# A two-layer graph network on one core: sum buffers, store pieces, the order of the node work, and the layout of the first layer's outputs

## The chip, the cores and the metric

The kernel runs on one core of a Trainium2 chip. The metric is the device time of one execution in microseconds (us), the median of the runs. The engines are PE (TensorE), DVE (VectorE), ACT (ScalarE), POOL (GpSimd) and SP (SyncE, which here only issues DMAs). Each engine takes its own instructions in order, and they meet at semaphores.

## The reference

There are 3125 nodes of 32 features and 53125 edges, sorted by their target node. All is float32.

```python
edge_index = jnp.stack([src, dst])
h = jnp.maximum(_layernorm(x, axis=-1), 0.0)
x = x + _L0_gnn_ref(h, src, dst, edge_attr_3, edge_attr_10, edge_weight, L0_gnn_W1, L0_gnn_W2)
h = jnp.maximum(_layernorm(x, axis=-1), 0.0)
x = x + _L1_gnn_ref(h, edge_index, ...)
```

Layer 0 is a tensor product per edge: a small network of the edge's 10 attributes gives weights, with which the source's and the target's features (8 scalars, 8 vectors of 3) and the edge's direction are combined into 8 scalars, 8 gates and 8 vectors. `tanh` of scalars and gates, times the edge weight, is summed over the edges of each target. Layer 1 is graph attention with 8 heads, then two norms around a two-layer network:

```python
alpha = jax.nn.leaky_relu(a_src[src] + a_dst[dst], NEG_SLOPE)
m = jax.ops.segment_max(alpha, dst, num_segments=n)
ea = jnp.exp(alpha - m[dst])
denom = jax.ops.segment_sum(ea, dst, num_segments=n)
msg = xp[src] * (ea / (denom[dst] + 1e-16))[..., None]
h = segment_sum(msg, dst).mean(axis=1) + bias_gat
h = layer_norm(h + x, g1, be1)
ff = jax.nn.relu(h @ w1 + b1) @ w2 + b2
return layer_norm(ff + h, g2, be2)
```

## The kernel before

Edges are laid out with 416 consecutive ones on each of the 128 partitions (J = 416), and worked through in G16 = 26 groups of 16 columns. Nodes lie as 25 tiles (A = 25) of 128. All order is written out by hand: each engine's block is one program.

**First layer.** POOL gathers one column of source rows at a time from `node_table0` (L358) into a ring of 8 chunks of 4 columns. ACT places sources and targets (L884, L873), PE turns them (L1120), and ACT copies the turned rows out (`take_turned`, L893) and the hidden layer (`take_hidden`, L900). PE makes weight units (L1140), DVE multiplies them with the hidden layer (L575, 12 per group), PE sums (L1150) and turns back (L1161). `take_tiles` (L918) on ACT copies 4 columns of 48 outputs from PSUM to `tp_out`, which lies as column by output. DVE makes the vector part (L583, L587), multiplies with weights and gates and writes the messages `msg`, which lie as feature by column (`scalar_messages` L595 and L596, `vector_messages` L601), and a scan (L606) makes running sums per target. `along_n` (L554, L556, L560) and `spread_starts` (L566) are DVE's other work in a group. The end rows of each target are then gathered.

**Second layer.** POOL gathers 416 columns of rows (L388) into four slots. For a group `g`, DVE makes `exponents(g)`; ACT takes the exponential and copies the values to PSUM (`weights`); DVE multiplies both into a sum buffer `z` (`weigh`, L734), and scans it in four quarters (`run_sums`, L745) with decay tables from ACT (`decays`, L1012). There are two sum buffers. ACT copies each finished buffer by edge in two halves into one of two staging buffers (`take_sums1`, L1035; maxima by `keep_max`, L1003), and SP stores that to `sums1` in DRAM (L336). `keep_max(g)` waits until the store of group `g - 2` has landed. ACT's program runs through `carry_sums`, two decays, half a copy, `weights`, two decays, the other half, `keep_max` and `weight_column` in each group.

**The end.** POOL clears `agg1` (L393, L394), waits for all stores, gathers one row per partition (`end_rows`), and writes a merged row back (L400), for targets that reach over a partition's end. Then it gathers the 25 node tiles' rows (L349), in four parts of 8, 6, 6 and 5. DVE scales each part (L790 to L799) with one ACT exponential between (L1076); PE turns the rows and adds the node's own (`turn_rows`, L1247 and L1248), ACT copies them out (L1071), and PE applies the heads' weights (`apply_heads`, L1258). After all 25 tiles DVE makes the first norm over 128x800, PE turns the 25 tiles one by one (L1200), and the network runs in groups of 512 columns (L1275, ReLU L1085, L1279). The second norm and the store of the output follow.

## Time and profile before

| | us |
|---|---|
| median of 3 runs | 1438.06 (1437.38 to 1438.06) |
| the profiled execution | 1436.38 |
| its span | 1434.6 |
| DVE, POOL busy | 1084.7, 951.9 |
| ACT, PE busy | 721.8, 639.2 |

The first layer takes the span's first 680 us or so, the second layer's loop runs to about 1300, and the rest is the end. Times in the rows are microseconds from the span's start. The granted clock of PE is given as a share of full speed (2.4 GHz), so 0.50 is 1.2 GHz.

### The profile page before, as it was taken

How to read it: one execution, taken by the hardware profiler on the slowest of the kernel's cores; microseconds unless marked ns; L12 is line 12 of the kernel's file. 1: busy time of each engine (PE TensorE's matmuls, PEld its weight loads, DVE VectorE, ACT ScalarE, POOL GpSimd, SP SyncE). 2: the span in 40 equal slices, each digit the busy share in tenths (PEclk: the TensorE clock that was granted, in tenths of full speed). 3: DMA queues.
4: the chain of work that ended last, by engine and by line, in shares of the span. 5: the costliest groups of instructions: out<-in, count | busy, mean ns of one | idle time of the engine just before them, and what ended most of it. 6: DMA issues, size and time to landing. Idle time of an engine off the chain costs nothing.

```text
span 1434.6 us, 13457 instructions
## 1 busy us (share of the span) xinstructions
PE 639.2 (45%) x4179; PEld 279.4 (19%) x4179; DVE 1084.7 (76%) x1174; ACT 721.8 (50%) x1165; POOL 951.9 (66%) x944
## 2 busy tenths in 40 slices
PE   6239999999999999997100000000000000000475
PEld 5113333333333333332000000000000000000463
DVE  9628999999999999998413777787777877783432
ACT  0025555555555555554000567776677667774121
POOL 0777777777777777760777777777777777732600
...
GB/s 286 12 85 25 39 46 39 39 46 39 39 38 39 46 39 39 46 30 23 18 60 25 27 137 144 144 125 101 144 144 144 112 115 144 144 126 139 96 1 11
DMA packets 70497, 111.00 MB, mean 77 GB/s; under 512 B 41713, under 2 KB 57021, under 8 KB 66970
## 3 DMA queue, kind: packets, MB, share of 16 engines
...
q14 instruction: 37, 0.30, 0.1%
...
## 4 chain that ended last, share of the span: by engine, by line
POOL 31%; issue 23%; PE 22%; DVE 18%; ACT 3%; DMA 2%; POOLq 0%; DVEq 0%; ACTq 0%; SPq 0%
POOL area_b L388 27%; PE banks L1140 9%; DVE area_b L575 6%; PE banks L1150 3%; PE banks L1120 2%; DVE area_b L554 2%; POOL at_starts L367 1%; PE banks L1098 1%; DVE area_a L601 1%; DVE area_b L745 1%; POOL agg L349 1%; ACT area_a L1035 1%; POOL at_starts L380 1%; ACT area_a L873 1%; DVE area_b L556 1%
## 5 line engine op out<-in xcount | busy, mean ns | idle before, releaser
L358 POOL DMA_INDIRECT area_a<-node_table,src_s x416 | 441.4, 1061 | 126.8 <-issue 126.5
L388 POOL DMA_INDIRECT area_b<-src_table,src_s x416 | 396.7, 954 | 126.8 <-issue 126.8
L575 DVE TENSOR_TENSOR area_b<-banks,area_b 128x1024 f32<-128x1024 f32 x312 | 370.3, 1214 | 16.2 <-PE banks L1140 12.8
L1140 PE MATMUL banks<-area_b 32*128 32x512 f32 x1248 | 290.3, 650 | 16.4 <-DVE area_b L575 13.5
L1227 PE MATMUL banks<-ident_s,chain_area 128*8 128x128 f32 x1 | 0.4, 378 | 577.2 <-DVE chain_area L758 577.2
L745 DVE TENSOR_TENSOR_SCAN area_b<-banks,area_b 128x1122 f32<-128x1122 f32 x104 | 250.6, 2470 | 0.1
L1035 ACT ACTIVATE area_a<-area_b 128x2112 f32<-128x2112 f32 x52 | 203.8, 3921 | 0.0
L1150 PE MATMUL banks<-area_b 128*32 128x512 f32 x1248 | 166.6, 607 | 0.0
L1012 ACT ACTIVATE banks<-area_e 128x1056 f32<-128x1056 f32 x104 | 107.0, 1044 | 59.7 <-DVE area_b L745 59.6
L734 DVE TENSOR_TENSOR area_b<-banks,area_e 128x4096 f32<-128x4096 f32 x26 | 115.0, 4423 | 13.6 <-ACT area_a L1035 12.2
L1140 PEld LDWEIGHTS banks<-area_b 32*128 32x128 f32 x1248 | 94.2, 186 | 148.3 <-DVE area_b L575 51.2
L893 ACT ACTIVATE area_b<-banks 128x512 f32<-128x512 f32 x104 | 61.6, 592 | 121.7 <-PE banks L1120 121.7
L1128 PE MATMUL banks<-area_b 10*128 10x512 f32 x208 | 117.2, 643 | 0.0
L1227 PEld LDWEIGHTS banks<-ident_s,chain_area 128*8 128x8 f32 x1 | 0.1, 85 | 577.3 <-DVE chain_area L758 577.3
L1120 PE MATMUL banks<-ident_s,area_a 128*128 128x128 f32 x416 | 69.6, 291 | 77.7 <-DVE area_a L560 74.6
L715 DVE TENSOR_TENSOR area_e<-area_b,area_a 128x128 f32<-128x128 f32 x26 | 10.5, 405 | 108.1 <-DMA area_b<-src_table,src_s 108.1
L900 ACT ACTIVATE area_b<-banks 128x512 f32<-128x512 f32 x104 | 61.8, 595 | 45.4 <-PE banks L1128 45.4
L991 ACT ACTIVATE area_e<-area_e 128x128 f32<-128x128 f32 x26 | 8.0, 309 | 145.7 <-DVE area_e L725 145.7
L1120 PEld LDWEIGHTS banks<-ident_s,area_a 128*128 128x128 f32 x416 | 44.4, 142 | 164.9 <-issue 93.7
L918 ACT ACTIVATE area_b<-banks 128x192 f32<-128x192 f32 x104 | 28.7, 328 | 91.0 <-PE banks L1161 91.0
L349 POOL DMA_INDIRECT agg<-sums,end_i x25 | 25.3, 1013 | 47.9 <-issue 47.9
L566 DVE TENSOR_TENSOR_SCAN area_a<-area_a 128x544 f32<-128x544 f32 x26 | 33.3, 1281 | 24.8 <-ACT area_a L865 24.8
(228 smaller groups left out, 1084.5 us busy)
## 6 DMA issues: line engine op xcount, KB each, us to landing
sums<-area_a SPq DMA_DIRECT2D x26, 2176.0 KB, 7.0
at_starts<-area_a SPq DMA_DIRECT2D x1, 6656.0 KB, 21.9
area_a<-node_table,src_s POOLq DMA_INDIRECT x416, 2.4
area_a<-at_starts SPq DMA_DIRECT2D x26, 256.0 KB
sums<-area_a SPq DMA_DIRECT2D x26, 256.0 KB, 2.1
area_b<-src_table,src_s POOLq DMA_INDIRECT x416
...
at_starts<-zero_f SPq DMA_DIRECT2D x1, 1664.0 KB, 10.0
```

Source lines behind the costliest of these rows:

```text
L358: pool.indirect_dma_start(xs_ring[:, c % AHEAD, j % TC, :], None, node_table0, bass.IndirectOffsetOnAxis(ap=src_s[:, j:j + 1], axis=0)).th ...
L388: pool.indirect_dma_start(rows1[:, g % SLOTS, j % 16, :], None, src_table1, bass.IndirectOffsetOnAxis(ap=src_s[:, j:j + 1], axis=0)).then_ ...
L575: dve.tensor_tensor(prod[:, c % 4, ORDER[o]], rep[:, n % 2], hid[:, c % 2, :].unsqueeze(1).to_broadcast([P, 2, CE]), ALU.mult).then_inc(pr ...
L734: dve.tensor_tensor(z[k][:, :, 0:C, 1:17], x_by_c[k].unsqueeze(1).to_broadcast([P, HEADS, C, 16]), w[k].unsqueeze(2).to_broadcast([P, HEAD ...
L745: dve.tensor_tensor_scan(of, f_[n % 2], of, 0.0, ALU.mult, ALU.add).then_inc(scanned1, 1)
L900: act.activation(hid[:, c % 2, :], hidden_p, ACT.Relu, scale=(2.0 / 10.0 / K) ** 0.5).then_inc(hidden_ready, 1)
L1012: act.activation(f[n % 2][:, :, :, 1:17], dif[g % 2][:, 1, 2 * q:2 * q + 2].unsqueeze(2).to_broadcast([P, 2, C1, 16]), ACT.Exp).then_inc(d ...
L1035: act.activation(sums1_by_edge[k][:, :, rows], z_[k].rearrange("p (n j) -> p j n", j=17)[:, 1:17, rows], ACT.Copy).then_inc(z_taken, 1)
L1120: ins = pe.transpose(turned_x[:, P * t:P * t + P], x_rows[:, c // RING % 2, TC * (c % RING) + t, :], ident_s[:])
L1128: pe.matmul(hidden_p, w1_s, emb_ring[:, c % RING, :], start=True, stop=True).then_inc(hidden_done, 1)
L1140: ins = pe.matmul(rep[:, n % 2, k, :], w_u[rows, slot, :], x_t[rows, c % 2, :], start=True, stop=True)
L1150: ins = pe.matmul(features[C * tile:C * tile + C, :], sumk_s[:, r, :], prod[:, (2 * m + tile // 2) % 4, r, tile % 2, :], start=o == 0, sto ...
```

## The change

- First layer: `tp_out`, `vbuf`, `sg` and `sgn` lie by feature, with the columns innermost. `take_tiles` turns the order as it copies (4 columns innermost, which lie 128 elements apart in PSUM), and DVE's products write `msg` in its own order.
- Second layer: three sum buffers in turn (`z_[g % 3]`). Waits for a free buffer look one group further back. `agg1` moves into the third buffer and the spare area behind it, DVE clears the spare part once before the loop, and POOL's memset L393 goes.
- Group 24 is copied by edge by POOL (`pool.tensor_copy`, two halves, semaphore `late_taken`), not by ACT.
- Group 25, the last: DVE multiplies and scans a quarter at a time (`last_run_sums`), ACT copies a quarter at a time (`take_piece`) and SP stores four pieces. ACT's order at the end is new.
- Node work: the 25 tiles go in three parts (`thirds`, 8, 8 and 9 tiles) through weights, turning, first norm, network, second norm and store. Four tiles are turned at once (`turn_quads`), and the first product of the network takes its rows from four row groups, for which `w1` is held four times. PE has two PSUM banks for turned rows instead of four.

```diff
--- before.py
+++ after.py
@@ -115,10 +115,10 @@
...
-        tp_out = g_.rearrange("p (s t c) -> p s t c", s=2, c=OUTS)
-        vbuf = v_.rearrange("p (t k w) -> p t k w", t=16, k=3)
-        sg = sg_.rearrange("p (t w) -> p t w", t=16)
-        sgn = sgn_.rearrange("p (t w) -> p t w", t=16)
+        tp_out = g_.rearrange("p (s c t) -> p s c t", s=2, c=OUTS)
+        vbuf = v_.rearrange("p (k w t) -> p k w t", t=16, k=3)
+        sg = sg_.rearrange("p (w t) -> p w t", t=16)
+        sgn = sgn_.rearrange("p (w t) -> p w t", t=16)
...
@@ -132,16 +132,15 @@
...
+        z0_, z1_, z2_, spare_, rows1_ = views(area_b, [Z1 * 17] * 4 + [SLOTS * 16 * ROW1])
+        z_ = (z0_, z1_, z2_)
+        hid1_, node_q = area_b[:, 15776:15776 + 17 * P], rows1_[:, 0:7 * P]
...
+        agg1 = area_b[:, 2 * Z1 * 17:2 * Z1 * 17 + A * SUM1].rearrange("p (a c) -> p a c", a=A)
...
@@ -331,14 +333,22 @@
...
-            for g in range(G16):
-                sp.wait_ge(z_taken, 2 * g + 2)
+            for g in range(G16 - 1):
+                if g < G16 - 2:
+                    sp.wait_ge(z_taken, 2 * g + 2)
+                else:
+                    sp.wait_ge(late_taken, 2)
                 sp.dma_start(edges_of(sums1)[:, 16 * g:16 * g + 16, :], sums1_by_edge[g % 2]).then_inc(sums1_out[g % 2], 16)
-            sp.wait_ge(result, 1)
-            full = N // P
-            sp.dma_start(out[0:full * P, :].rearrange("(a b) c -> b a c", b=P), hn[:, 0:full, :]).then_inc(written, 16)
-            sp.dma_start(out[full * P:N, :], hn[0:N - full * P, full, :]).then_inc(written, 16)
-            sp.wait_ge(written, 32)
+            for q in range(4):
+                sp.wait_ge(piece_taken, q + 1)
+                cols = last_rows(q) if q < 3 else slice(Z1 // 4 * 3, SUM1)
+                sp.dma_start(edges_of(sums1)[:, J - 16:J, cols], sums1_by_edge[(G16 - 1) % 2][:, :, cols]).then_inc(sums1_out[(G16 - 1) % 2], 16)
+            for k, part in enumerate(thirds):
+                sp.wait_ge(result, k + 1)
+                full = min(part.stop, N // P)
+                sp.dma_start(out[part.start * P:full * P, :].rearrange("(a b) c -> b a c", b=P), hn[:, part.start:full, :]).then_inc(written, 16)
+            sp.dma_start(out[N // P * P:N, :], hn[0:N % P, N // P, :]).then_inc(written, 16)
...
@@ -389,18 +399,23 @@
...
             pool.memset(end_rows, 0.0).then_inc(agg_set, 1)
-            pool.wait_ge(z_taken, 2 * G16 - 2)
-            pool.memset(agg1[:, :, 0:Z1], 0.0).then_inc(agg_set, 1)
+            late = G16 - 2
+            pool.wait_ge(m_taken, late + 1)
+            pool.wait_ge(scanned1, 4 * late + 4)
+            for half in range(2):
+                rows = slice(Z1 // 2 * half, Z1 // 2 * half + Z1 // 2)
+                pool.tensor_copy(sums1_by_edge[late % 2][:, :, rows], z_[late % 3].rearrange("p (n j) -> p j n", j=17)[:, 1:17, rows]).then_inc(late_taken, 1)
...
-            pool.wait_ge(agg_set, 4)
-            for k in range(2):
-                pool.wait_ge(sums1_out[k], 8 * G16)
+            pool.wait_ge(agg_set, 3)
+            pool.wait_ge(sums1_out[0], 8 * G16)
+            pool.wait_ge(sums1_out[1], 8 * G16 + 48)
...
@@ -575,31 +590,29 @@
...
-                dve.tensor_tensor(vbuf, vbuf, out_of(g, 24, 24).rearrange("p t (k w) -> p t k w", k=3), ALU.add).then_inc(post_read, 1)
...
-            to = msg[:, :, 1:17].rearrange("p c t -> p t c")
+                dve.tensor_tensor(vbuf, vbuf, out_of(g, 24, 24).rearrange("p (k w) t -> p k w t", k=3), ALU.add).then_inc(post_read, 1)
...
-                dve.tensor_tensor(to[:, :, 0:8], sg[:, :, 0:8], weight_of(g), ALU.mult)
-                dve.tensor_tensor(sgn, sg[:, :, 8:16], weight_of(g), ALU.mult).then_inc(gates_read, 1)
+                dve.tensor_tensor(msg[:, 0:8, 1:17], sg[:, 0:8], weight_of(g), ALU.mult)
+                dve.tensor_tensor(sgn, sg[:, 8:16], weight_of(g), ALU.mult).then_inc(gates_read, 1)
...
-                step(dve.tensor_tensor(to[:, :, 8:32].rearrange("p t (w k) -> p t k w", k=3), vbuf,
-                                       sgn.unsqueeze(2).to_broadcast([P, 16, 3, 8]), ALU.mult))
+                step(dve.tensor_tensor(msg[:, 8:32, 1:17].rearrange("p (w k) t -> p k w t", k=3), vbuf,
+                                       sgn.unsqueeze(1).to_broadcast([P, 3, 8, 16]), ALU.mult))
...
@@ -699,6 +712,7 @@
...
+            step(dve.memset(spare_[:, 0:agg1.shape[1] * SUM1 - Z1 * 17], 0.0))
...
-                if g >= 2:
-                    dve.wait_ge(z_taken, 2 * g - 2)
-                dve.tensor_tensor(z[k][:, :, 0:C, 1:17], x_by_c[k].unsqueeze(1).to_broadcast([P, HEADS, C, 16]),
+                if g >= 3:
+                    dve.wait_ge(z_taken, 2 * g - 4)
+                dve.tensor_tensor(z[g % 3][:, :, 0:C, 1:17], x_by_c[k].unsqueeze(1).to_broadcast([P, HEADS, C, 16]),
                                   w[k].unsqueeze(2).to_broadcast([P, HEADS, C, 16]), ALU.mult).then_inc(weighed, 1)
 
+            def last_run_sums():
...
+                for q in range(4):
+                    heads = slice(2 * q, 2 * q + 2)
+                    step(dve.tensor_tensor(z[g % 3][:, heads, 0:C, 1:17], x_by_c[k].unsqueeze(1).to_broadcast([P, 2, C, 16]),
+                                           w[k][:, heads].unsqueeze(2).to_broadcast([P, 2, C, 16]), ALU.mult))
+                    of = z_[g % 3][:, PIECE * q:PIECE * q + PIECE]
+                    dve.wait_ge(decay_ready, 4 * g + q + 1)
+                    dve.tensor_tensor_scan(of, f_[q % 2], of, 0.0, ALU.mult, ALU.add).then_inc(scanned1, 1)
+
             exponents(0)
-            for g in range(G16):
+            for g in range(G16 - 1):
                 weigh(g)
                 if g < G16 - 2:
                     exponents(g + 1)
                 run_sums(g)
-                if g == G16 - 2:
-                    exponents(g + 1)
-
-            last_m, last_z = m[1][:, :, 16:17].rearrange("p h j -> p (h j)"), z[1][:, :, :, 16:17].rearrange("p h c j -> p h (c j)")
+            exponents(G16 - 1)
+            last_run_sums()
+
...
-            step(dve.tensor_tensor(nt[:], hn[:], row(bias_g), ALU.add))
...
+            def first_norm(k):
+                part = thirds[k]
+                n = part.stop - part.start
+                dve.wait_ge(gat_done, k + 1)
+                dve.wait_ge(scaled1, k + 1)
+                dve.tensor_tensor(nt[:, part, :], nt[:, part, :], banks[:, 3, 0:C * n].rearrange("p (a c) -> p a c", c=C), ALU.add).then_inc(gat_read, 1)
+                dve.wait_ge(gat_read, k + 1)
+                layer_norm(hn[:, part, :], nt[:, part, :], agg[:, part, :], part)
...
+                dve.tensor_tensor(hn[:, part, :], hn[:, part, :], row_of(be1_r, part), ALU.add).then_inc(nodes_in, 1)
+
+            def second_norm(k):
...
+            node_weights(0)
+            node_weights(1)
+            first_norm(0)
+            node_weights(2)
+            first_norm(1)
+            second_norm(0)
+            first_norm(2)
+            second_norm(1)
+            second_norm(2)
...
@@ -914,9 +956,9 @@
...
-                    to = tp_out[:, g % 2, TC * (2 * m % RING + half):TC * (2 * m % RING + half) + TC, :]
-                    ins = act.activation(to.rearrange("p t (k n) -> p t k n", k=2),
-                                         back[:].rearrange("p (t h k n) -> p t h k n", t=TC, h=2, k=2)[:, :, half, :, 0:3 * U], ACT.Copy)
+                    to = tp_out[:, g % 2, :, TC * (2 * m % RING + half):TC * (2 * m % RING + half) + TC]
+                    ins = act.activation(to.rearrange("p (k n) t -> p k n t", k=2),
+                                         back[:].rearrange("p (t h k n) -> p h k n t", t=TC, h=2, k=2)[:, half, :, 0:3 * U], ACT.Copy)
...
@@ -1051,39 +1101,91 @@
...
-                if g == G16 - 2:
-                    weights(g + 1)
-                if g >= 1:
-                    take_sums1(g - 1, 1)
-                keep_max(g)
-                if g + 1 < G16:
+                if g < G16 - 2:
+                    if g >= 1:
+                        take_sums1(g - 1, 1)
+                    keep_max(g)
                     weight_column(g + 1)
...
+            end = G16 - 1
+            take_values(end)
+            take_exps(end)
+            weight_column(end)
+            carry_sums(end - 1)
+            decays(end, 0)
+            decays(end, 1)
+            keep_max(end - 1)
+            take_sums1(end - 2, 1)
+            decays(end, 2)
+            decays(end, 3)
+            keep_max(end)
+            for q in range(4):
+                take_piece(q)
...
-            def take_rows(part):
...
-            for k in range(len(parts)):
...
+            first_of, second_of, third_of = (pairs_of(part) for part in thirds)
+            node_exp(0)
+            for g in first_of:
+                take_rows(g)
+            node_exp(1)
+            variance_root(thirds[0])
+            for g in second_of[0:2]:
+                take_rows(g)
+            node_exp(2)
+            for g in second_of[2:4]:
+                take_rows(g)
+            take_quads(0)
+            relus(0)
+            variance_root(thirds[1])
+            for g in third_of[0:3]:
+                take_rows(g)
+            variance_root(thirds[0])
+            for g in third_of[3:5]:
+                take_rows(g)
+            take_quads(1)
+            relus(1)
+            variance_root(thirds[2])
+            take_quads(2)
+            relus(2)
+            variance_root(thirds[1])
+            variance_root(thirds[2])
...
@@ -1231,53 +1325,86 @@
...
-                    pe.wait_ge(taken1, g - 3)
+                if g >= 2:
+                    pe.wait_ge(taken1, g - 1)
...
+            def ffn(k):
...
+                for half in range(2):
+                    if half:
+                        pe.wait_ge(half_done, k + 1)
+                    for b in range(2):
+                        rows = slice(C * (2 * half + b), C * (2 * half + b) + C)
+                        ins = pe.matmul(banks[:, 6 + b, 2 * P * half:2 * P * half + 2 * P], f1_s[rows, :], node_q[rows, P * first:P * first + 2 * P],
+                                        start=True, stop=True)
+                    if not half:
+                        ins.then_inc(half_done, 1)
...
+            gat(0)
+            gat(1)
+            turn_quads(0)
+            ffn(0)
+            gat(2)
+            turn_quads(1)
+            ffn(1)
+            turn_quads(2)
+            ffn(2)
```

The first place is ACT at the end of the second layer's loop, from the last copy of the values (L994, then L1040) on; `L1035` (then `L1085`) is `take_sums1`, `L1003` (then `L1054`) `keep_max`, `L1012` (then `L1063`) `decays`. Before:

```order
L991 ACTIVATE area_e<-area_e 128x128 [waits diffs_ready]
L994 ACTIVATE banks<-area_b 128x512 [waits weighed]
L1035 ACTIVATE area_a<-area_b 128x16x132 [waits scanned1,m_taken]
L1003 ACTIVATE area_a<-area_e 128x16x8 [waits sums1_out0]
L1028 ACTIVATE area_b<-area_e 128x8x16 [waits z_taken,z_carried,weights_ready]
L1019 ACTIVATE area_b<-area_b 128x264 [waits scanned1]
L1012 ACTIVATE banks<-area_e 128x66x16 [waits scanned1] x2
L1035 ACTIVATE area_a<-area_b 128x16x132 [waits scanned1,m_taken]
L1012 ACTIVATE banks<-area_e 128x66x16 [waits scanned1] x2
L1035 ACTIVATE area_a<-area_b 128x16x132 [waits scanned1,m_taken]
L1003 ACTIVATE area_a<-area_e 128x16x8 [waits sums1_out1]
L1035 ACTIVATE area_a<-area_b 128x16x132 [waits scanned1,m_taken] x2
```

With the change:

```order
L1040 ACTIVATE banks<-area_b 128x512 [waits weighed,rows1_landed1]
L1033 ACTIVATE area_e<-area_e 128x128 [waits diffs_ready]
L1078 ACTIVATE area_b<-area_e 128x8x16 [waits z_taken,z_carried,weights_ready]
L1069 ACTIVATE area_b<-area_b 128x264 [waits scanned1]
L1063 ACTIVATE banks<-area_e 128x66x16 [waits scanned1] x2
L1054 ACTIVATE area_a<-area_e 128x16x8 [waits sums1_out0]
L1085 ACTIVATE area_a<-area_b 128x16x132 [waits scanned1,m_taken]
L1063 ACTIVATE banks<-area_e 128x66x16 [waits scanned1] x2
L1054 ACTIVATE area_a<-area_e 128x16x8 [waits sums1_out1]
L1114 ACTIVATE area_a<-area_b 128x16x66 [waits scanned1] x4
```

The second half of group 23 (the one L1085) stands behind the column, the carry, two decays and the maxima of group 24; group 24's two copies are gone, and group 25 is copied in four pieces (L1114) behind its maxima.

The second place is ACT in the node work: `node_diffs` waits are the exponentials, `turned1` the copies of turned rows (`take_rows`), `var_ready` the roots of the norms. Before:

```order
L1076 ACTIVATE banks<-banks 128x128 [waits node_diffs]
L1076 ACTIVATE banks<-banks 128x96 [waits node_diffs]
L1071 ACTIVATE area_a<-banks 128x512 [waits turned1] x4
L1076 ACTIVATE banks<-banks 128x96 [waits node_diffs]
L1071 ACTIVATE area_a<-banks 128x512 [waits turned1] x3
L1076 ACTIVATE banks<-banks 128x80 [waits node_diffs]
L1071 ACTIVATE area_a<-banks 128x512 [waits turned1] x5
L1071 ACTIVATE area_a<-banks 128x256 [waits turned1]
L828 ACT_TABLE_LOAD
L828 ACTIVATE st<-st,eps_s 128x25 [waits var_ready]
```

With the change:

```order
L1144 ACTIVATE banks<-banks 128x128 [waits node_diffs]
L1138 ACTIVATE area_a<-banks 128x512 [waits turned1] x4
L1144 ACTIVATE banks<-banks 128x128 [waits node_diffs]
L876 ACT_TABLE_LOAD
L876 ACTIVATE st<-st,eps_s 128x8 [waits var_ready]
L1138 ACTIVATE area_a<-banks 128x512 [waits turned1] x2
L1144 ACT_TABLE_LOAD
L1144 ACTIVATE banks<-banks 128x144 [waits node_diffs]
L1138 ACTIVATE area_a<-banks 128x512 [waits turned1] x2
L1150 ACTIVATE area_b<-banks 128x256 [waits nodes_turned]
L1158 ACTIVATE area_b<-banks,b_s 128x512 [waits ffn_done]
```

The exponential of part 1 stands behind all four copies of part 0, and roots of the first norm stand between the exponentials and the copies, with table loads before them.

## Rows read from the trace of the kernel before

**Rows 1.** Busy time by stretch: PE, PEld, DVE, ACT, POOL, clock, DMA share, GB/s.
```profile
400.00:600.00 200.00, 184.23 (x1171) 66.57 (x1168) 189.23 (x228) 112.64 (x274) 155.82 (x146) 1.00 0.18 42
```

**Rows 2.** First layer, 120 to 660 us, DVE by line: total, mean ns, idle before.
```profile
L554 DVE TENSOR_TENSOR area_b<-area_a,area_e 128x384 f32<-128x384 f32 x49 | 27.1, 554 | 19.1 <-ACT area_a L875 19.1
...
L601 DVE TENSOR_TENSOR area_a<-area_b 128x384 f32<-128x384 f32 x24 | 21.1, 877 | 0.0
...
L595 DVE TENSOR_TENSOR area_a<-area_b,area_e 128x128 f32<-128x128 f32 x24 | 8.9, 371 | 0.0
...
L596 DVE TENSOR_TENSOR area_b<-area_b,area_e 128x128 f32<-128x128 f32 x24 | 6.7, 279 | 0.0
```

**Rows 3.** First layer, 120 to 660 us, ACT by line, same columns.
```profile
L893 ACT ACTIVATE area_b<-banks 128x512 f32<-128x512 f32 x99 | 58.6, 592 | 108.9 <-PE banks L1120 108.9
...
L918 ACT ACTIVATE area_b<-banks 128x192 f32<-128x192 f32 x99 | 27.3, 327 | 86.7 <-PE banks L1161 86.7
...
L859 ACT ACTIVATE area_a<-area_a 128x512 f32<-128x512 f32 x24 | 26.6, 1109 | 0.8
```

**Rows 4.** Timeline of the first layer: start, us, engine, line, operation, idle before.
```profile
416.71 0.57 ACT L893 ACTIVATE area_b<-banks 128x512 f32<-128x512 f32 x1
...
417.62 0.30 PEld L1140 LDWEIGHTS banks<-area_b 32*128 32x128 f32 x4 [0.84 <-ACT area_b L893]
...
418.21 1.28 DVE L566 TENSOR_TENSOR_SCAN area_a<-area_a 128x544 f32<-128x544 f32 x1
...
418.39 1.85 POOL L358 DMA_INDIRECT area_a<-node_table,src_s  x1 [0.30 <-issue]
```

**Rows 5.** Timeline, end of the second layer's loop.
```profile
1282.11 3.92 ACT L1035 ACTIVATE area_a<-area_b 128x2112 f32<-128x2112 f32 x1
...
1286.16 4.42 DVE L734 TENSOR_TENSOR area_b<-banks,area_e 128x4096 f32<-128x4096 f32 x1 [5.25 <-ACT area_a L1035]
...
1290.62 9.65 DVE L745 TENSOR_TENSOR_SCAN area_b<-banks,area_b 128x1122 f32<-128x1122 f32 x4
...
1300.50 5.60 POOL L393 MEMSET area_b<- 128x6600 f32 x1 [28.70 <-ACT area_a L1035]
...
1300.78 7.76 ACT L1035 ACTIVATE area_a<-area_b 128x2112 f32<-128x2112 f32 x2
```

**Rows 6.** Chain that ended last, from 1300 us: start, us, what.
```profile
1308.57 6.56 DMA sums<-area_a
...
1326.80 0.33 POOL area_b L349
...
1339.67 0.27 ACT banks L1076
...
1345.97 0.80 PE banks L1247 x2
...
1399.04 1.85 PE banks L1279 x8
...
1400.89 2.00 PE banks L1275 x2
...
1428.48 0.99 DVE hn L818
```

**Rows 7.** The page's DMA issues: count, KB each, us to landing.
```profile
sums<-area_a SPq DMA_DIRECT2D x26, 2176.0 KB, 7.0
...
sums<-area_a SPq DMA_DIRECT2D x26, 256.0 KB, 2.1
```

**Rows 8.** Busy time by stretch at the end, columns as in Rows 1.
```profile
1391.00:1395.00 4.00, 3.90 (x19) 2.25 (x20) 0.05 (x1) 2.02 (x4) 0.00 (x0) 0.50 0.02 4
...
1400.00:1420.00 20.00, 19.27 (x57) 12.57 (x56) 0.62 (x1) 3.12 (x5) 0.00 (x0) 0.50 0.00 0
```

**Rows 9.** Timeline of the node work: GpSimd's last gather, DVE's first use of PE's result.
```profile
1358.08 1.00 POOL L349 DMA_INDIRECT area_b<-sums,end_i  x1 [0.30 <-issue]
...
1381.91 0.62 DVE L805 TENSOR_TENSOR nt<-nt,banks 128x448 f32<-128x448 f32 x1 [12.49 <-PE banks L1258]
```

229 lines of the change are left out of this document (121 added, 108 removed).

## The prediction, made before the run

> **What bounds the kernel now.** I read the views in this order: the busy time by stage, then the groups of instructions in the first layer, then the timeline at the seams, then the chain that ended last. In the first layer DVE is busy 190 of 200 us and PE 184 [rows 1]. DVE runs there in one unbroken row for half of each group of 16 edge columns and is let go by PE and ACT in the other half. GpSimd issues 146 gathers in the same 200 us, 16 in 21.9 us, and each follows the one before by 0.30 us [rows 1, 4]: it never waits at a semaphore, and it is no faster than DVE. The second layer's loop goes by GpSimd's 416 gathers. What follows the last gather is a serial tail, and the change aims at that: DVE waits 5.25 us before its last product, ACT copies the last group in two halves that end at 1308.54 (1300.78 + 7.76), and one store of 2.2 MB takes 6.56 us more [rows 5, 6]. The 25 node gathers start at 1326.80, PE turns the nodes' rows from 1345.97 until DVE gets them at 1381.91, and the result is ready at 1429.47 (1428.48 + 0.99) [rows 6, 9]. I write S for the first node gather: in the kernel before, PE starts at S + 19.2 and the result stands at S + 102.7.
>
> **First layer, outputs by feature.** The two products that write the messages (L601, L595) now write runs of 16 neighbours instead of single elements 17 or 51 apart. L601 takes 877 ns for 384 elements where L554 takes 554; L595 takes 371 for 128 where L596, which writes in order, takes 279 [rows 2]. I price both at their neighbours: 0.32 + 0.09 = 0.41 us a group, 26 groups, 10.7 us. The bounds are nothing (the cost lies in something other than the order of writing) and 10.7. They stand in the unbroken half of the group, so all of it should show. The two other products of this part already read and write in order and stay.
>
> ACT pays for it. Its copies out of PSUM (L918, two halves of 192 elements, twice a group) now read every 128th element instead of runs of 24. No row shows ACT reading PSUM out of order. The nearest are 512 elements of PSUM read in order, 592 ns, and 512 of SBUF read out of order, 1109 ns: 1.0 ns an element more [rows 3]. By that L918 goes from 327 to about 520 ns, 0.38 us more for a pair. Behind it on ACT stand the copies of sources and L893, for which PE waits: L893 ends at 417.28 (416.71 + 0.57) and PE takes it at 417.62 [rows 4], so 0.34 us of cover. What is left over costs 0.05 us a group, 1.3 us in all. The bounds are 0 and, with no cover at all, 0.38 x 26 = 10. First layer: 10.7 - 1.3 = **9.4 us** less.
>
> The Trainium skill ("SBUF — State Buffer", Door 1: The DMA port swizzle) speaks against this edit: PSUM is read in lines of 8 bytes, and patterns that leave them significantly slow matmuls down. [...]
>
> **Second layer's loop.** A third sum buffer loosens the wait of the products on ACT's copies. In the loop the gathers set the pace, so this is worth nothing until the last groups. The new DVE memset of 2312 elements stands before a wait of DVE for the start rows and is covered; the 5.60 us memset that leaves GpSimd [rows 5] was covered by the last store as well.
>
> **The last two groups.** The times here are those of the kernel before. ACT has the exponentials and values of group 25 done at about 1282.1, where it now began a 3.9 us copy [rows 5]. It now goes on to the column, the carry and two decay tables and is at 1284.4 after group 24's maxima. DVE starts its product at 1282.2 instead of 1286.16, in quarters: 4 x (1.1 + 2.4) = 14.5 us, so its last scan ends near 1296.9 instead of 1300.3. That is 3.4 us, but it is not what ends last. ACT's second half of group 23 (3.9 us) moves behind all that and ends at 1288.3; only then can SP store group 23, and that store takes 7.0 us [rows 7], to 1295.3. Group 25 uses the same staging buffer, so ACT stands at keep_max(25) until the store has landed, with all four pieces queued behind it. From 1295.7 the four pieces take 3.93 / 2 = 2.0 us each, to 1303.6. The last piece is 0.6 MB in 2048 rows of 296 bytes: between 2.1 us (256 KB in 2048 rows) [rows 7] and 6.6 (a whole group) [rows 6]; I take 3.2, nearer the first since the count of rows is its own. It lands at 1306.8 instead of 1315.13, 8.3 us less.
>
> GpSimd's copy of group 24 must fit beside it. It starts when the maxima are in, at 1284.4, and its two halves have 2112 elements each. No row has GpSimd copying: its memset makes 6600 elements in 5.60 us, so at least 1.8 us a half, and ACT's same half takes 3.9 [rows 5]. I take 4: done by 1292.4, store landed by 1299.4, before the last piece is copied. Its share of the DMA engines I put at 0.8 us. Store side: **7.5 us** less; the bounds are 0 and 9. By the Trainium skill ("GPSIMD Engine Reference", 7. Performance pitfalls for Q7 kernels) reads in steps over 8 bytes cost 2.9 cycles an element at 1.2 GHz, by which a half would take an estimated 5.1 us, and the sum would be some 1 us worse.
>
> **The node work in three parts.** S is 11.7 us after the last landing as before. Part 0 is unchanged to S + 19.2. PE's work per pair of node tiles is (1381.91 - 1345.97 - 2.3) / 12.5 = 2.69 us, where 2.3 is my estimate for a slow start: after it stood idle, PE ran from 1391 to 1395 at 0.50 of its clock (1.2 GHz) [rows 8], and four microseconds at half speed cost some 2. Step by step:
> - Part 0 on PE: 4 x 2.69 + 2.3, to S + 32. ACT's exponential for part 1 now stands behind all four take_rows of part 0, so DVE, ready at S + 23.3 (16 gathers of 1.30, as from 1326.80 to the last at 1358.08 [rows 6, 9], and the landing), waits to S + 31.6. Then the weights take 6.0 us (1339.94 to 1345.97 in part 0 [rows 6]), and PE, idle 5.5 us, starts part 1 at S + 37.7.
> - Part 1: 4 x 2.69 + 2.3 (the clock has fallen), to S + 50.7. The root of part 0's norm and a table load stand in ACT's queue here; both meet waits.
> - Part 0's network: transposes 0.6, ACT's copy 0.5, first product 1.5, ReLU 1.5, second product 8/4 x 1.85 = 3.7 [rows 6]: 7.8 us, to S + 58.5. The first product has 1024 columns; alone they cost 2.00 per 512 [rows 6], so at most 4.0. It goes in row groups side by side; I take 1.5 and keep 4.0 as the other end.
> - Part 2: 4.5 x 2.69 + 2.3 = 14.4, to S + 72.9. Part 1's network, 7.8, to S + 80.7. Part 2's network with nine tiles: 9.2, to S + 89.9.
> - The last norm with nine tiles: eleven wide operations at about 0.46 (between the 279 ns and 554 ns of [rows 2]) and the small ones: 5.4, to S + 95.3.
> From this I take 1.3 for stretches of the network that still run at 2.4 GHz: S + 94 against S + 102.7, **8.7 us** less. With the clock high throughout it would be S + 86, with first products one after another S + 101. In the kernel before the network ran at 0.50 of the clock [rows 8], which is what I go by.
>
> **The output.** Only the last third is written behind the last result; before, all 390 KB were, and the span ended 5.1 us behind it. 1.5 us less, bounds 0 and 3.4.
>
> Sum: 9.4 + 7.5 + 8.7 + 1.5 = 27.1 us. The profiled execution took 1436.38 us, so 1409.3; the median of the runs is 1.7 above it, which gives **1411 us**.
>
> **Rivals.**
> - GpSimd's gathers become the bound in the first layer. For: a gather that began beside a DVE scan with both inputs in SBUF took 1.85 us and ended 0.75 after the scan, where the usual one takes 0.94 [rows 4]; 16 undisturbed would take 19.9 us, so 2 us a group go to such meetings, and its pace equals DVE's without any wait. If the meetings do not shrink with DVE's group (21.5 instead of 21.9), its small lead is used up and the first layer keeps most of its length. Against: the equal pace looks like a phase lock, which would follow. Price: up to 9.4 us, 1420. Chance 0.10.
> - GpSimd's copy is slow. At 8 us a half it ends at 1300.4, its store lands at 1307.4, and four pieces of about 1.7 us follow in the same queue: 1314, and the store side gives 1. 1417. Chance 0.08.
> - The other side: ACT's reads across PSUM. Everything gained is 28 us, 1.08 us a group. A pair of L918 that grows by 1.08 + 0.34 = 1.42 us eats it, each copy from 327 to 1040 ns; from there on the kernel is slower than before. At 1.3 us a copy, 1440 or more. For: nothing measured, only that the access is new. Against: SBUF reads out of order cost a factor of two, not three. Chance 0.06.
> - The node stage runs at 2.4 GHz: S + 86, 1403. Chance 0.08.
> That the third buffer does not do what it says holds in part and is in the sum: the last group still waits for a store.
>
> **How the numbers follow.** My forecast has 0.68, and its own range is 1405 to 1417. The range of 1402 to 1421 takes in the first two rivals and most of the fourth and leaves out the slower one and the ends. Faster by over 0.2% (3 us, about what a measurement of this kernel can tell from no change) 0.92, within 0.02, slower 0.06.
>
> **What would show it.** First layer: DVE's L601 at 550 ns and L595 at 280, 16 gathers in 21.5 us, L918 near 520 ns. If L918 is above 1 us, the third rival; if DVE waits for gathers, the first. Last groups: ACT idle at keep_max(25) for some 5 us; GpSimd's copies near 4 us; last landing 8 us earlier relative to the last gather. Node stage: DVE waiting 8 us for the second exponential, PE idle 5.5 us before part 1, and the network at the lower clock. I am wrong if the first product's row groups run one after another, or if the wait at keep_max(25) is absent.

## The result, and the profile after

| | before | changed |
|---|---|---|
| median of the runs | 1437.72 us | 1422.68 us (1421.79 to 1424.42) |
| span of the profiled execution | 1434.6 us | 1420.0 us |

The ratio is 0.9898, with a 95% interval of 0.9881 to 0.9915: 15 us faster, where I had forecast 1411 us, 27 faster, and a range that ended at 1421. I split the 14.6 us between the two spans at three landmarks that both traces have: the start of the last group's exponentials on DVE (1278.96, now 1270.95), the first node gather S (1326.80, now 1323.39), and the end of DVE's last operation (1429.47, now 1416.73).

| term | forecast | measured |
|---|---|---|
| first layer and loop, up to the last exponentials | -9.4 | -8.0 |
| last two groups, up to S | -7.5 | +4.6 |
| node work, S to the result | -8.7 | -9.3 |
| output | -1.5 | -1.9 |

Nearly all of the miss is in the second row. The chain of waits of the changed kernel, from 1276 us, against [rows 6]:

```profile
1276.39 3.85 ACT area_a L1085
1280.26 6.58 DMA sums<-area_a
1287.28 7.67 ACT area_a L1114 x4
1295.43 16.31 DMA sums<-area_a
1312.60 2.88 DMA area_e<-sums,head_end
```

The last piece is copied at 1294.95 (1287.28 + 7.67), as forecast: 1303.6 in the time of the kernel before is 1295.6 here. Its store takes 16.31 us where I had put 3.2. The kernel before stored the whole group in 6.56 [rows 6]. Timeline of the same place, against [rows 5] (start, us, engine, line, operation, idle before; the line of SPq is the time in which SP issued the four stores):

```profile
1274.28 1.23 DVE L769 TENSOR_TENSOR area_b<-banks,area_e 128x1024 f32<-128x1024 f32 x1 [1.37 <-ACT area_b L1069]
...
1276.46 7.76 POOL L407 COPY area_a<-area_b 128x2112 f32<-128x2112 f32 x2 [11.94 <-ACT area_a L1054]
...
1286.47 2.50 DVE L773 TENSOR_TENSOR_SCAN area_b<-banks,area_b 128x1122 f32<-128x1122 f32 x1
1286.86 0.42 ACT L1054 ACTIVATE area_a<-area_e 128x128 f32<-128x128 f32 x1 [4.10 <-DMA sums<-area_a]
1287.18 7.76 ACT L1114 ACTIVATE area_a<-area_b 128x1056 f32<-128x1056 f32 x4
...
1289.22 10.77 SPq L345 DMA_DIRECT2D sums<-area_a  x4
```

Up to the store each step of the forecast is there: DVE's last scan ends at 1288.97, GpSimd's two copies take 3.9 us each, and ACT stands 4.1 us at keep_max(25) for the store of group 23 (forecast: some 5). Then the DMA engines (stretches in the columns of [rows 1]; the last two are DMA share and GB/s), first of the changed kernel, then of the kernel `one_store` below:

```profile
1296.00:1300.00 4.00, 0.00 (x0) 0.00 (x0) 0.00 (x0) 0.00 (x0) 0.00 (x0) 0.50 1.39 91
1300.00:1304.00 4.00, 0.00 (x0) 0.00 (x0) 0.00 (x0) 0.00 (x0) 0.00 (x0) 0.50 1.41 88
1304.00:1308.00 4.00, 0.00 (x0) 0.00 (x0) 0.00 (x0) 0.00 (x0) 0.00 (x0) 0.50 1.40 101
```

```profile
1296.00:1298.00 2.00, 0.00 (x0) 0.00 (x0) 0.00 (x0) 0.00 (x0) 0.00 (x0) 0.50 0.99 418
1298.00:1300.00 2.00, 0.00 (x0) 0.00 (x0) 0.00 (x0) 0.00 (x0) 0.00 (x0) 0.50 0.98 418
```

The share is near 1 or above it in both (above 1 means that packets of one DMA engine overlap in time), so the DMA engines have work throughout, but they move about 90 GB/s in one and 418 in the other. No compute engine is busy in these 12 us.

In the first layer, the stretch of [rows 1] is as full as before, so DVE still sets the pace, with 149 gathers instead of 146 in it:

```profile
400.00:600.00 200.00, 187.12 (x1190) 67.75 (x1188) 189.96 (x232) 114.58 (x281) 154.79 (x149) 1.00 0.16 41
```

The lines that answer to [rows 2] and, in the second fence, [rows 3]:

```profile
L614 DVE TENSOR_TENSOR area_a<-area_b 128x384 f32<-128x384 f32 x24 | 13.1, 548 | 0.0
...
L608 DVE TENSOR_TENSOR area_a<-area_b,area_e 128x128 f32<-128x128 f32 x24 | 6.8, 282 | 0.0
```

```profile
L960 ACT ACTIVATE area_b<-banks 128x192 f32<-128x192 f32 x101 | 27.9, 328 | 88.2 <-PE banks L1263 88.2
```

The vector messages (L614) fell from 877 to 548 ns, the scalar ones (L608) from 371 to 282, and ACT's copy out of PSUM (L960) stayed at 328 ns (327 before). GpSimd's gathers in the same stretch, 120 to 660 us, before, with the change, and in `layout_only` below, which changes nothing but the layout:

```profile
L358 POOL DMA_INDIRECT area_a<-node_table,src_s x380 | 405.7, 1068 | 115.8 <-issue 115.8
```

```profile
L368 POOL DMA_INDIRECT area_a<-node_table,src_s x380 | 397.8, 1047 | 115.9 <-issue 109.1 <-ACT area_a L928 6.8
```

```profile
L358 POOL DMA_INDIRECT area_a<-node_table,src_s x380 | 397.9, 1047 | 115.9 <-issue 115.9
```

The gap before a gather stayed at 0.30 us: the sum is 115.9 us in the changed kernel and 115.8 before, so the 6.8 us that the changed kernel's line puts down to ACT are no added wait. What changed is the mean gather, 1047 ns instead of 1068. Sixteen gathers with their gaps now take 21.6 us instead of 22.0, which is what DVE's group lost. So the gathers followed DVE's shorter group, and did not hold it back.

### The profile page after: what moved, and what is told of

The parts are those of the page before. It is cut to its first block, busy times and chain, and to the rows that moved or that the text cites. A ratio compares the mean times of both kernels' runs of the same rounds, so it can differ in the third digit from the quotient of the medians.

```text
span 1420.0 us, 13528 instructions
## 1 busy us (share of the span) xinstructions
PE 632.9 (45%) x4173; PEld 279.2 (20%) x4173; DVE 1081.0 (76%) x1212; ACT 714.6 (50%) x1166; POOL 946.4 (67%) x945
## 4 chain that ended last, share of the span: by engine, by line
POOL 32%; issue 23%; PE 22%; DVE 16%; ACT 4%; DMA 3%; POOLq 0%; DVEq 0%; ACTq 0%; SPq 0%
POOL area_b L398 27%; PE banks L1242 9%; DVE area_b L590 6%; PE banks L1252 3%; PE banks L1222 2%; DVE area_b L569 2%; DMA sums<-area_a 2%; POOL at_starts L377 2%; PE banks L1200 1%; DVE area_b L759 1%; POOL agg L359 1%; POOL at_starts L390 1%; PE banks L1336 1%; ACT area_a L915 1%; DVE area_b L571 1%
## 5 line engine op out<-in xcount | busy, mean ns | idle before, releaser
L368 POOL DMA_INDIRECT area_a<-node_table,src_s x416 | 432.6, 1040 | 126.9 <-issue 119.8
L590 DVE TENSOR_TENSOR area_b<-banks,area_b 128x1024 f32<-128x1024 f32 x312 | 370.5, 1215 | 15.8 <-PE banks L1242 12.5
L759 DVE TENSOR_TENSOR_SCAN area_b<-banks,area_b 128x1122 f32<-128x1122 f32 x100 | 241.0, 2469 | 0.1
L1085 ACT ACTIVATE area_a<-area_b 128x2112 f32<-128x2112 f32 x48 | 188.2, 3920 | 0.0
L1063 ACT ACTIVATE banks<-area_e 128x1056 f32<-128x1056 f32 x104 | 107.0, 1045 | 58.6 <-DVE area_b L759 58.1
L748 DVE TENSOR_TENSOR area_b<-banks,area_e 128x4096 f32<-128x4096 f32 x25 | 109.9, 4396 | 1.4 <-ACT banks L1040 1.4
L960 ACT ACTIVATE area_b<-banks 128x192 f32<-128x192 f32 x104 | 28.7, 328 | 91.1 <-PE banks L1263 91.1
```

Of the source, the lines that this page charges most:

```text
L368: pool.indirect_dma_start(xs_ring[:, c % AHEAD, j % TC, :], None, node_table0, bass.IndirectOffsetOnAxis(ap=src_s[:, j:j + 1], axis=0)).th ...
L590: dve.tensor_tensor(prod[:, c % 4, ORDER[o]], rep[:, n % 2], hid[:, c % 2, :].unsqueeze(1).to_broadcast([P, 2, CE]), ALU.mult).then_inc(pr ...
L748: dve.tensor_tensor(z[g % 3][:, :, 0:C, 1:17], x_by_c[k].unsqueeze(1).to_broadcast([P, HEADS, C, 16]), w[k].unsqueeze(2).to_broadcast([P, ...
L759: dve.tensor_tensor_scan(of, f_[n % 2], of, 0.0, ALU.mult, ALU.add).then_inc(scanned1, 1)
L1063: act.activation(f[n % 2][:, :, :, 1:17], dif[g % 2][:, 1, 2 * q:2 * q + 2].unsqueeze(2).to_broadcast([P, 2, C1, 16]), ACT.Exp).then_inc(d ...
L1085: act.activation(sums1_by_edge[k][:, :, rows], z_[g % 3].rearrange("p (n j) -> p j n", j=17)[:, 1:17, rows], ACT.Copy).then_inc(z_taken, 1)
```

## Experiments

Each ran beside the kernel before on the same chip, and a ratio is against those runs. The kernel before had medians from 1435.85 to 1437.90 us there, so differences of a microsecond or two between experiments are read from ratios and traces. "After the issue" means from the issue of a store to its landing. The diffs are shortened; the counts in the waits for the stores, which change with their number, are left out.

**One store instead of four.** The edit to the changed kernel:

```diff
-            for q in range(4):
-                sp.wait_ge(piece_taken, q + 1)
-                cols = last_rows(q) if q < 3 else slice(Z1 // 4 * 3, SUM1)
-                sp.dma_start(edges_of(sums1)[:, J - 16:J, cols], ...)
+            sp.wait_ge(piece_taken, 4)
+            sp.dma_start(edges_of(sums1)[:, J - 16:J, :], ...)
...
```

> The changed kernel with one edit: group 25 is still copied in four pieces, but SP stores it once, after the fourth. Theory A (the four stores are slow because they cut each partition's 17 KB into 64 rows of 264 to 296 bytes; 8192 rows took from 1289.22 to 1311.74): the last piece is copied at 1294.9 as before, one whole store takes 6.6 us and lands at 1301.6, 10 us earlier, so about 1412.6 us. Rival B (the DMA engines were still full with group 24's store, or the last store waits for something else than its own rows): it lands later than 1308, 3 us or less are gained, 1420 or more.

Measured: ratio 0.9839 (0.9826 to 0.9851), 1413.16 us. The chain:

```profile
1294.95 6.56 DMA sums<-area_a
1302.37 2.88 DMA area_e<-sums,head_end
```

The whole store lands at 1301.51, where Theory A had 1301.6. The profiled span is 1409.9 us instead of 1420.0: this one edit brings back 10.1 of the 12.5 us by which the forecast of 27.1 missed the measured 14.6.

**Two stores**, with halves of the columns after pieces 2 and 4:

```diff
-            for q in range(4):
+            for q in (1, 3):
                 sp.wait_ge(piece_taken, q + 1)
-                cols = last_rows(q) if q < 3 else slice(Z1 // 4 * 3, SUM1)
+                cols = slice(0, Z1 // 2) if q == 1 else slice(Z1 // 2, SUM1)
...
```

> The changed kernel with one edit: group 25 is stored in two halves (after pieces 2 and 4), 4096 rows of 528 and 560 bytes instead of 8192 of 264 and 296. Theory A1 (a row costs the same whatever its length here, 22.5 us for 8192): 11.3 us of work from 1291.1, so it lands at 1302 to 1304, 8 to 9 us earlier, 1414 us. Theory A2 (rows this short cost by their bytes): 20 us of work from 1291.1, it lands at 1311, no gain, 1422.

Ratio 0.9838 (0.9825 to 0.9850), 1412.44 us; the second half landed 6.82 us after the issue, at 1300.55. By the two ratios that is 8.6 us less than the changed kernel, where A1 had 8 to 9; A2 is out. But with half as many rows the last store took well under half as long (6.8 against 16.3), so the number of rows was not the whole price either. That led to the stores by themselves, below.

**The old end of the loop, with the third buffer**: ACT copies groups 24 and 25 in halves as before, GpSimd copies nothing, one store each.

```diff
-            exponents(G16 - 1)
-            last_run_sums()
+                if g == G16 - 2:
+                    exponents(g + 1)
...
-            for q in range(4):
-                take_piece(q)
+            for half in range(2):
+                take_sums1(G16 - 1, half)
...
```

> The changed kernel with the end of the second layer's loop as it was (ACT copies group 24 and 25 in halves, no copy by GpSimd, one store for group 25), but with three sum buffers and the rest of the change. DVE's last product no longer waits for the copy of group 23. My reckoning from the rows: last landing 36 us after the last group's exponentials begin or 1.5 us less, where the changed kernel has 40.8; 1417 us, 5 us faster than the changed kernel. If the four stores were not what costs, it is slower than the changed kernel by the 7.5 us that I predicted for its store side, 1430.

Ratio 0.9866 (0.9851 to 0.9880), 1416.29 us. The last landing is at 1305.44 (1298.90 + 6.54): 1.7 us better than the kernel before moved 8.0 us forward (1307.1), and 6.3 better than the changed kernel. The rearranged end as built was thus worse than the old one; with one store it is 3.9 us better (1301.5).

**The layout alone**, in the kernel before:

```diff
-        tp_out = g_.rearrange("p (s t c) -> p s t c", s=2, c=OUTS)
+        tp_out = g_.rearrange("p (s c t) -> p s c t", s=2, c=OUTS)
...
-                step(dve.tensor_tensor(to[:, :, 8:32].rearrange("p t (w k) -> p t k w", k=3), vbuf,
+                step(dve.tensor_tensor(msg[:, 8:32, 1:17].rearrange("p (w k) t -> p k w t", k=3), vbuf,
...
```

> The kernel before with one edit: the first layer's outputs lie by feature. Theory A (the gain is all in the vector messages, 0.33 us a group; the scalar messages start the next instruction after 0.2 us either way): last product of the first layer 8 us earlier, 1429.6 us, and the copies out of PSUM stay at 328 ns. Theory B (my prediction: 0.41 us a group less 0.05 for ACT): 1428.3, with copies of 520 ns. If the other parts of the change shared in the 8 us, it gains less than 6: 1431 or more.

Ratio 0.9944 (0.9931 to 0.9956), 1428.28 us, 7.6 us less than the 1435.85 beside it. The time alone does not choose: it is the very number of Theory B, but with a kernel before that ran 2 us faster than when the theories were written. The trace chooses. ACT's copy takes 328 ns, not 520, and the last vector messages of the first layer start at 661.56 instead of 670.19, 8.6 us earlier, which is 26 times 0.33: Theory A. Why the 90 ns of the scalar messages bring nothing is in the timelines, before and after:

```profile
668.65 0.36 DVE L595 TENSOR_TENSOR area_a<-area_b,area_e 128x128 f32<-128x128 f32 x1
668.87 0.27 DVE L596 TENSOR_TENSOR area_b<-area_b,area_e 128x128 f32<-128x128 f32 x1
669.05 1.21 DVE L575 TENSOR_TENSOR area_b<-banks,area_b 128x1024 f32<-128x1024 f32 x1
```

```profile
660.89 0.28 DVE L608 TENSOR_TENSOR area_a<-area_b,area_e 128x128 f32<-128x128 f32 x1
661.09 0.28 DVE L609 TENSOR_TENSOR area_b<-area_b,area_e 128x128 f32<-128x128 f32 x1
661.30 1.22 DVE L590 TENSOR_TENSOR area_b<-banks,area_b 128x1024 f32<-128x1024 f32 x1
```

From the first start to the third it is 0.40 us before and 0.41 after. An independent instruction starts before the one ahead of it has ended, so its duration is not what it costs. From the vector messages to the scan behind them, which has to wait for them, it is 0.91 us before (670.19 to 671.10) and 0.58 after (662.43 to 663.01).

**What a store of 2048 rows costs by itself.** After the fourth piece SP sends the stores one by one, each when the one before has landed:

```diff
+            for n, cols in enumerate((slice(0, 124), slice(124, 254), slice(254, SUM1))):
+                sp.wait_ge(sums1_out[1], 16 * (G16 // 2 - 1) + 16 * n)
+                sp.dma_start(edges_of(sums1)[:, J - 16:J, cols], ...)
```

> The changed kernel with group 25 stored, after its fourth piece, in three stores one behind another, each waiting for the one before to land: 124 columns (rows of 496 bytes), 130 columns (520 bytes), 18 columns (72 bytes), 2048 rows each. It measures what a store of 2048 short rows costs by itself. Theory A (the same price for each row, 33 to 44 ns on each of the 16 DMA engines, from 4096 rows of 528 bytes and 8192 of 264): about 4.2 to 5.6 us and 2 us of latency each, 496 and 520 bytes alike. Theory B (a row below 512 bytes is dearer than a longer one): the 496-byte store takes longer than the 520-byte one by 2 us or more. The Trainium skill (DMA: Bandwidth & Descriptors, Specifications) has this edge at 512 bytes. The kernel as a whole lands its last store at 1294.9 plus the sum of the three, 1313 or so, about 1424 us.

The chain gives 6.88, 10.24 and 5.39 us:

```profile
1295.45 6.88 DMA sums<-area_a
1302.35 10.24 DMA sums<-area_a
1312.60 5.39 DMA sums<-area_a
```

Neither theory: the 520-byte rows took much longer than the 496-byte ones. What sets them apart is that they begin at byte 496 and end at 1016 of an edge's 1088 bytes, both off a step of 32 bytes (the step that the later runs below single out), while the other two have one such end each. So I formed Theory C, by where rows begin and end. Two more such kernels, cut at columns 66, 132, 198 (the changed kernel's own pieces) and at 64 and 192:

> The changed kernel's own four stores of group 25 (rows of 264, 264, 264 and 296 bytes, 2048 rows each), but sent after the fourth piece and each only when the one before has landed. It measures the disputed cost by itself. My prediction had 3.2 us for such a store. Theory A (short rows are dear by themselves): 6 to 9 us each. Theory C (a store is dear where its rows begin or end off a 16-byte step in DRAM, as the 520-byte one with 10.2 us did, while the 496-byte one took 6.9): each of the four touches such an end at column 66 or 198 and is dear, 7 us or more for 264 bytes. If each alone takes near 3 us, it is their being in flight together that costs. The last landing comes at 1295 plus the sum, 1320 to 1330, the kernel takes 1430 to 1440 us.

> As alone_pieces, but three stores with all row ends on steps of 64 bytes: 256, 512 and 320 bytes, 2048 rows each. Theory A (price by row, or dearer below 512 bytes): the 256-byte store takes as long as the 264-byte ones of alone_pieces. Theory C (the ends are what costs): 3 to 4 us for 256 bytes, 5 to 6 for 512 bytes, well under the 6.9 us of the 496-byte store.

Chains of the two:

```profile
1295.99 4.98 DMA sums<-area_a
1300.98 8.33 DMA sums<-area_a
1309.33 8.32 DMA sums<-area_a
1317.67 5.30 DMA sums<-area_a
```

```profile
1294.08 3.89 DMA sums<-area_a
1297.98 5.09 DMA sums<-area_a
1303.09 4.17 DMA sums<-area_a
```

Theory C holds in that the ends count: 256 bytes on the steps take 3.9 us, 264 bytes take 5.0 with one end off and 8.3 with both ends off. It missed in part: it had every one of the four pieces dear, 7 us or more for 264 bytes, and one end off costs only about 1.1 us.

**The cuts moved in the changed kernel**, with nothing else changed; the diff is that of `cuts_64`, `cuts_60` has 60, 132, 196 and `cuts_56` has 56, 120, 184:

```diff
-                cols = last_rows(q) if q < 3 else slice(Z1 // 4 * 3, SUM1)
+                cols = slice((0, 64, 128, 192, 272)[q], (0, 64, 128, 192, 272)[q + 1])
```

> The changed kernel with one edit: the four stores of group 25 are cut at columns 64, 128 and 192 (bytes 256, 512, 768) instead of 66, 132 and 198, still 8192 short rows, each store sent with its piece. Theory A (number of rows): no gain, the last store takes some 16 us to land, 1422.7 us. Theory C (ends off their steps): the last store lands 4 to 7 us after its issue at 1295.4, 9 to 12 us are gained, 1411 to 1414 us.

> As cuts_64, but cut at columns 60, 132 and 196 (bytes 240, 528, 784): ends on steps of 16 bytes but not of 32 or 64. If it is 16 bytes that matter, as 528 in two_stores suggests, it runs as cuts_64 does; if 64 (or 32), it is as slow as the changed kernel, 1422.7 us; by Theory A 1422.7 us too.

> The changed kernel with the four stores of group 25 cut at columns 56, 120 and 184 (bytes 224, 480, 736): on steps of 32 bytes, none on a step of 64. If a step of 32 bytes is what counts, it runs as cuts_64 does, with a last landing 7 us after its issue, 1413.6 us. If the step is 64 bytes, it is slow as cuts_60 and the changed kernel are, 16 to 18 us after its issue, 1422 to 1425 us.

The last store of `cuts_60`, `cuts_56` and `cuts_64`, from their chains:

```profile
1296.46 17.62 DMA sums<-area_a
```

```profile
1296.41 8.04 DMA sums<-area_a
```

```profile
1295.06 7.11 DMA sums<-area_a
```

| cuts at bytes | on steps of | last store, us after the issue | ratio |
|---|---|---|---|
| 264, 528, 792 (the changed kernel) | 8 | 16.31 | 0.9898 |
| 240, 528, 784 | 16 | 17.62 | one run, 1424.52 us |
| 224, 480, 736 | 32 | 8.04 | 0.9842 (0.9822 to 0.9861) |
| 256, 512, 768 | 64 or more | 7.11 | 0.9832 (0.9809 to 0.9855) |

All four have 8192 short rows. Steps of 16 bytes are as dear as steps of 8, and steps of 32 nearly as cheap as 64, so the step that counts is 32 bytes. The price of the dear stores varies: `exp_early_only` below has the stores of the changed kernel, and its last one took 19.91 us.

The Trainium skill ("Collectives: The Full Stack", Rules for kernel authors) asks for buffers aligned to 32 bytes, to prevent a read-modify-write; the edge agrees with it, while the mechanism is seen in no run here. The Trainium skill also has a bound of 512 bytes, below which a DMA does a read-modify-write and is short of line rate ("DMA: Bandwidth & Descriptors", Specifications). That short rows are slow per byte agrees: on aligned cuts the DMA engines, with work all the time, move 228 GB/s, against 418 for the whole store.

```profile
1298.00:1300.00 2.00, 0.00 (x0) 0.00 (x0) 0.00 (x0) 0.00 (x0) 0.00 (x0) 0.50 1.31 228
```

But the length does not explain the dear stores: 2048 rows of 256 bytes on their steps take 3.9 us, of 520 bytes off them 10.2.

**Ends or neighbours.** The stores of `alone_pieces` in another order (columns 66 to 132 first, then 0, 198, 132):

> The four stores of alone_pieces, again one behind another, in another order: bytes 264 to 528 first, then 0 to 264, then 792 to 1088, then 528 to 792. Theory E (both ends of a row off the step are what costs): 8.3, 5.0, 5.3 and 8.3 us as in alone_pieces, and the same time as it. Theory N (a row is dear where the store before it wrote the other part of the line that its end lies in): the first takes 5 us or so, since its neighbours are not written yet, and the last, with both neighbours written, 8.3 us or more; the sum is 3 us less.

They took 8.58, 5.47, 5.25 and 8.45 us. The first had no neighbour written before it and was as dear, and the sum did not shrink: Theory E, and Theory N is out.

**Which side.** Two stores of 256-byte rows from columns put elsewhere in the other staging buffer:

```diff
+            for n, (to, of) in enumerate(((slice(64, 128), b[:, :, 66:130]), (slice(130, 194), b[:, :, 192:256]), ...
```

> The changed kernel with group 25 stored after its pieces in five stores one behind another. The first has 2048 rows of 256 bytes that begin and end off a 32-byte step in SBUF (bytes 264 to 520 of the staging buffer) and on it in DRAM (256 to 512); the second has rows of 256 bytes on steps in SBUF (768 to 1024) and off them in DRAM (520 to 776); then bytes 0 to 256, 512 to 520 and 776 to 1088. ACT makes two more copies for them. If the DRAM side is what costs: 3.9 us for the first (as the 256-byte store of alone_aligned) and 8.3 for the second. If the SBUF side: 8.3 and 3.9. If both count: about 6 each. The kernel as a whole takes some 1430 to 1440 us.

```profile
1300.04 3.90 DMA sums<-area_a
1303.95 8.64 DMA sums<-area_a
```

Both ends off the step in SBUF alone cost nothing (3.90, as the aligned 3.89), both off it in DRAM cost 4.7 us for 2048 rows (8.64).

**Better versions.** With one store, DVE, idle behind its last scan, takes two of the four pieces:

```diff
+            dve.wait_ge(scanned1, 4 * G16)
+            dve.wait_ge(sums1_out[1], 16 * (G16 // 2 - 1))
+            for q in (2, 3):
+                dve.tensor_copy(sums1_by_edge[1][:, :, last_rows(q)], ...).then_inc(piece_taken, 1)
...
```

> The kernel with one store for group 25, and DVE copies the pieces 2 and 3 after its last scan while ACT copies 0 and 1. Theory A (DVE copies 1056 elements out of order in about 1.2 us): both engines are done near 1291.5, the store lands 3.4 us earlier than with one_store, 1409.7 us. Theory B (DVE is as slow at it as ACT, 1.94 us a piece): 1293, 2 us earlier, 1411. If the store itself waited for something else, nothing is gained, 1413.

```profile
1287.45 2.12 DVE L785 COPY area_a<-area_b 128x1056 f32<-128x1056 f32 x2
```

DVE needs 1.06 us for a piece, ACT 1.94. Ratio 0.9809 (0.9795 to 0.9822), 1407.90 us, against 0.9839 with one store.

Then the exponential of part 1, moved ahead in ACT's queue:

```diff
             node_exp(0)
-            for g in first_of:
+            for g in first_of[0:2]:
                 take_rows(g)
             node_exp(1)
+            for g in first_of[2:4]:
+                take_rows(g)
             variance_root(thirds[0])
```

> The changed kernel with one edit: ACT's exponential for part 1 of the node work stands behind two of part 0's four copies of turned rows, not behind all four. Theory A (the wait of DVE for it, 8.05 us, is what makes PE idle 5.1 us before part 1 and start it at the lower clock): part 1 starts on PE 5 us earlier and without the slow start, 6 to 7 us gained, 1416 us. Theory B (PE's idle time is made up later, at the networks, which wait for DVE's norms): 3 us or less, 1420.

> dve_pieces and exp_early_only together. If the two gains lie in different places of the chain they add: 3.4 + 9.5 us from the store side and 6.5 from the node work, 1403 us. If one hides the other, 1407 or more.

Alone it gave 0.9887 (0.9872 to 0.9902), 1419.27 us, 3.4 less than the changed kernel's median and only 1.6 by the two ratios, whose intervals overlap. As a time that is Theory B's number, but not for Theory B's reason. From S (1326.65) to the result (1413.38) the node work takes 86.7 us instead of 93.3, the 6.6 of Theory A, so nothing is made up at the networks; in the profiled run the misaligned last store took 19.91 us instead of 16.31 and gave 3.6 of it back. With the store whole the gain comes through: the two edits together run at 0.9758 (0.9745 to 0.9771), 1400.94 us, 7.0 below `dve_pieces`, which ran beside it. That is Theory A, and the fastest version here. In the changed kernel DVE waits for the exponential, and PE then for DVE:

```profile
1354.63 0.27 DVE L825 TENSOR_TENSOR area_e<-area_b,banks 128x64 f32<-128x64 f32 x1 [8.05 <-ACT banks L1144]
...
1360.65 0.80 PE L1336 MATMUL banks<-ident_s,area_b 128*128 128x128 f32 x2 [5.09 <-DVE area_a L830]
```

In `exp_early` DVE's wait is down to 2.13 us, and PE has no gap before part 1:

```profile
1334.37 0.26 DVE L828 TENSOR_TENSOR area_e<-area_b,banks 128x64 f32<-128x64 f32 x1 [2.13 <-ACT banks L1147]
```

## Why the prediction missed, step by step

**The step that failed** is the last piece's store: "The last piece is 0.6 MB in 2048 rows of 296 bytes: between 2.1 us (256 KB in 2048 rows) and 6.6 (a whole group); I take 3.2". It took 16.31 us, outside both bounds and 13.1 us more than forecast. That is the whole miss of the store side, which went from -7.5 forecast to +4.6 measured, 12.1 us. The 1.0 us between the two is the rest: the last piece was copied 0.65 us before its forecast and stored 0.48 us after that, and the 0.8 us kept for GpSimd's store did not show. Three things were wrong in the step.
- The lower bound was misread. A store of the first layer is not 2048 rows: each partition's 16 rows of 128 bytes lie side by side. The DMA view of the kernel before, 400 to 422 us, has only 368 packets in the hardware queue for that store, a 256 KB load and four more loads together:

```profile
q1 hardware_dynamic: 368, 0.61, 8.7%
issues: line engine op xcount, KB each, median us to landing
...
sums<-area_a SPq DMA_DIRECT2D x1, 256.0 KB, 2.1
```

- The upper bound assumed that less data can't take longer than more. The cut by columns turned 128 rows of 17 KB into 8192 short ones, six of whose eight ends lay off a 32-byte step in DRAM. By itself the last piece's store takes 5.3 us (`alone_pieces`); in the changed kernel it stands behind the three before it, whose 1.6 MB are still on their way.
- Cutting the store was worth nothing even without that fault. With the ends on their steps (`cuts_64`) the last store still took 7.1 us, not 3.2, and landed at 1302.17, no earlier than the whole store of `one_store` (1301.51). So of the 13.1 us some 9.2 lie in the ends of the rows (16.31 against 7.11) and 3.9 in short rows that are in flight together. No run came to 3.2 us: 2048 rows of 320 bytes, on their steps and alone, took 4.17.

**The other steps.** First layer: 8.0 for 9.4. The 0.09 us of the scalar messages were counted and bring nothing; ACT's 1.3 us were charged and don't exist, since it reads every 128th element of PSUM in 328 ns. Against the rows that is 0.33 x 26 = 8.6. The two errors partly cancelled, which was luck. The third rival (ACT's reads) and the first (gathers as the bound) did not come about.

The last scan ended where I had it (1288.97 here, 1296.97 in the time of the kernel before, against 1296.9), but not by my sum: 4 x (1.1 + 2.4) is 14.0, not 14.5. A quarter takes 1.2 + 2.5 us.

GpSimd's copy: 3.9 us a half, where I took 4; the estimate of 5.1 from the Trainium skill ("GPSIMD Engine Reference", 7. Performance pitfalls for Q7 kernels) was too high for it. The second rival is out: the copy ends at 1284.2, the last piece 11 us later.

Node work, in us behind S, forecast and measured: exponential of part 1 there at 31.6 and 31.2; part 1 on PE from 37.7 and 37.3; network of part 0 done 58.5 and 57.8; part 2 turned 72.9 and 71.2; networks done 80.7 and 78.6, then 89.9 and 88.1; result 94 and 93.3. The first product of part 0's network took 2.3 us, where I took 1.5 and would have had 4.0 with its row groups one after another, so they ran side by side. The clock, in the columns of [rows 8]:

```profile
1375.00:1380.00 5.00, 3.63 (x16) 2.92 (x16) 2.83 (x9) 2.85 (x4) 0.00 (x0) 0.50 0.00 0
1385.00:1390.00 5.00, 5.00 (x47) 5.00 (x46) 0.08 (x1) 1.61 (x4) 0.00 (x0) 1.00 0.00 0
1400.00:1410.00 10.00, 7.71 (x36) 5.80 (x35) 5.10 (x14) 2.20 (x5) 0.00 (x0) 0.50 0.00 0
```

PE turned part 2 without a break, and from 1385 on at 2.4 GHz. The first network from 1375 on, and the last one, in which PE stood still for ACT's ReLU, ran at 1.2 GHz. So the fourth rival (all at 2.4 GHz) did not come about either, and this part of the sum held to 0.6 us.

The range was too narrow for what it held: the bounds of the store side, 0 to 9 us of gain, left out a loss, although the change cut a store in a way that no row showed.
